# Sums of the weights on TensorE, both signs finished by VectorE instead of GpSimd

**Profiler page.** The page is one execution under the profiler, slowest core; times in us unless marked ns, Lnnn a source line. Parts: engine busy times, 40 slices in busy tenths (PEclk is TensorE's granted clock), DMA queues, the critical chain, the costliest instruction groups (busy, mean ns, idle before and its releaser), DMA issues.

```text
span 534.6 us, 8217 instructions
## 1 busy us (share of the span) xinstructions
PE 489.4 (92%) x2427; PEld 310.4 (58%) x2427; DVE 418.1 (78%) x811; ACT 241.1 (45%) x431; POOL 100.8 (19%) x99
## 2 busy tenths in 40 slices
PE   4975789959899979999999879999999999999997
PEld 3454657747678757787787534444444444444443
DVE  5742998749987659887777868888888888888886
ACT  2433435734446355532234444444444445554542
POOL 4021882047720067600000000000000000000000
PEclk9879779998799979999999999999999999999999
DMA  7443144322362313332221023433444444333333
GB/s 268 131 141 79 62 125 119 105 79 62 96 183 77 74 35 79 79 79 63 75 51 34 16 28 83 94 86 91 93 93 93 93 93 93 88 82 83 84 83 106
DMA packets 81555, 47.79 MB, mean 89 GB/s; under 512 B 50419, under 2 KB 74227, under 8 KB 81284
## 3 DMA queue, kind: packets, MB, share of 16 engines
q1 hardware_dynamic: 78916, 39.16, 29.8%
q10 hardware_dynamic: 2624, 8.46, 4.8%
HBM read 19.62 MB, written 8.39 MB: 52 GB/s over the span
## 4 chain that ended last, share of the span: by engine, by line
PE 76%; DVE 11%; issue 6%; ACT 3%; DMA 2%; POOL 1%; SPq 1%; POOLq 0%; DVEq 0%
PE ps L965 27%; PE ps L980 13%; PE ps L894 13%; PE ps L905 12%; PE ps L878 4%; DVE step L673 2%; DMA x_all<-in_enc 1%; PE ps L927 1%; PE ps L888 1%; PE ps L915 1%; PE ps L852 1%; PE ps L876 1%; DVE x1s L686 1%; DVE region L703 1%; DVE region L243 1%
## 5 line engine op out<-in xcount | busy, mean ns | idle before, releaser
L965 PE MATMUL ps<-up_q,zq_all 128*128 128x464 bf16 (+1 forms) x768 | 154.6, 357 | 2.6 <-DVE region L746 2.6
L965 PEld LDWEIGHTS ps<-up_q,zq_all 128*128 (+1 forms) x768 | 74.7, 98 | 77.8 <-issue 2.8
L905 PE MATMUL ps<-x1s,toep 128*128 128x512 f32 x288 | 85.2, 445 | 19.9 <-DVE x1s L686 19.8
L894 PE MATMUL ps<-weff,yT 128*128 128x512 f32 x384 | 102.1, 415 | 0.0
L894 PEld LDWEIGHTS ps<-weff,yT 128*128 128x128 f32 x384 | 74.9, 195 | 15.0
L980 PE MATMUL ps<-down_q,region 128*128 128x512 bf16 (+1 forms) x352 | 81.3, 379 | 0.7 <-DVE x_all L786 0.7
L538 ACT ACTIVATE region<-region,gst 128x1376 f32<-128x1376 f32 x31 | 44.7, 1442 | 80.0 <-DVE gst L761 80.0
L905 PEld LDWEIGHTS ps<-x1s,toep 128*128 128x128 f32 x288 | 57.8, 210 | 33.3 <-DVE x1s L686 20.6
L530 ACT ACTIVATE region<-ps,rowdeq 128x464 f32<-128x464 f32 (+1 forms) x96 | 58.6, 635 | 29.7 <-PE ps L965 29.6
L746 DVE SCALAR_TENSOR_TENSOR region<-ps,rowdeq,region 128x464 f32<-128x464 f32 (+1 forms) x96 | 66.2, 689 | 1.4
L749 DVE TENSOR_REDUCE gmax<-region 128x1 f32<-128x464 f32 (+1 forms) x96 | 60.5, 631 | 3.3
(11 more groups left out here) (129 smaller groups left out, 511.2 us busy)
## 6 DMA issues: line engine op xcount, KB each, us to landing
region<-in_x SPq DMA_DIRECT2D x32, 256.0 KB, 2.8
x1p<-x_all SPq DMA_DIRECT2D x128, 64.0 KB, 2.1
out<-x_all SPq DMA_DIRECT2D x56, 128.0 KB, 1.7
x_all<-in_fw ACTq DMA_DIRECT2D x8, 688.0 KB, 4.5
x_all<-in_fw ACTq DMA_DIRECT2D x5, 512.0 KB, 3.7
x_all<-in_fT SPq DMA_DIRECT2D x1, 1024.0 KB
x_all<-in_wbT SPq DMA_DIRECT2D x1, 1024.0 KB, 9.5
out<-x_all SPq DMA_DIRECT2D x4, 256.0 KB, 2.1
```

Of the source, the lines that this page charges most:

```text
L894: last = mm(o, yT[yn][:, r, :], weff[wn][:, r, :], start=False, stop=(r == PH - 1 and n == 2))
L905: last = mm(ps[:, 4 + d % 2, :], toep[wn][:, s0:s0 + PH, :].rearrange("p r c -> p (r c)"), x1s[xn][:, :, 1 + dq:1 + dq + Q], start=(dq == ...
L965: last = mm(ps[:, bank + half, 0:width], zq_all[:, t, r, :], up_q[half][:, r, c0:c0 + width], start=(r == 0), stop=(r == PH - 1))
```

**Starting point.**

| what | before |
|---|---|
| median of three runs | 535.61 us (535.34 to 535.78) |
| the profiled execution | 536.39 us, span in the trace 534.6 us |
| TensorE busy | 489.4 us (92%) |
| VectorE busy | 418.1 us (78%) |
| ScalarE busy | 241.1 us (45%) |
| GpSimd busy | 100.8 us (19%) |
| mean granted TensorE clock | 0.958 of full speed |

**Computes.**

```python
# x: (128, 32, 512) float32
x = x + first_ffn(first_cond(x, cond_128))       # folded into one 512x512 matrix
z = grouped_conv(x) + ctx                        # taps 9, 4 groups
def weight_quant(w):                             # three weights: 1376x512, 1376x512, 512x1376
    s = jnp.clip(jnp.mean(jnp.abs(w)), 1e-5, None)
    return jnp.clip(jnp.round(w / s), -1.0, 1.0) * s
def bitlinear(a, w):
    return act_quant(a) @ weight_quant(w).T      # act_quant: 8 bits, one scale per row
h = silu(bitlinear(z, w1)) * bitlinear(z, w3)
x = x + bitlinear(h, w2)
```

**Patch.** GpSimd does nothing more for the weights. The sum over partitions becomes a matmul with a 128x128 matrix of ones, inside the step's transpose of the row maxima; VectorE reduces its result and forms the mean, minus half and plus half at the end of a step. ScalarE forms `Relu(Sign(-w - half))`, and VectorE combines `(w > half) - that` in one operation per part, at the start of a step. The steps at which weights are summed and signed are shifted by one to three, the second and the third weight's mean have steps of their own, and the loops of TensorE and VectorE are unrolled around them.

```diff
-SUM_AT = (TILES, 7, 14)
-SIGN_AT = (2, 9, 17)
-WEIGHTS_END = SIGN_AT[2] + WPARTS
+SUM_AT = (TILES, 8, 16)
+MEAN_AT = (2, 10, 19)
+SIGN_AT = (3, 11, 20)
+WEIGHTS_END = 27
...
-            for w in range(3):
-
-                parts = weight_parts(w)
-                pool.wait_ge(w_abs, PH * w + len(parts))
-                link(nc.gpsimd.partition_all_reduce(wtot[:, w, :], wsum[:, w, :], P, bass.bass_isa.ReduceOp.add))
...
-                for i, (rows, src, dst, width) in enumerate(parts):
-                    link(nc.gpsimd.tensor_scalar(neg[0:rows, 0:width], src, whalf[0:rows, w:w + 1], None, ALU.is_lt))
-                    pool.wait_ge(w_above, PH * w + i + 1)
-                    link(nc.gpsimd.tensor_tensor(dst, dst, neg[0:rows, 0:width], ALU.subtract))
-                    nc.gpsimd.nop().then_inc(w_free, 1)
...
-                nc.scalar.activation(dst, src, ACT.Sign, bias=whalf[0:rows, w:w + 1]).then_inc(w_sign, 1)
+                nc.scalar.activation(dst, src, ACT.Sign, bias=whalf[0:rows, w:w + 1], scale=-1.0).then_inc(w_sign, 1)
...
+            def weight_mean(w):
+
+                dve.wait_ge(w_total_mm, w + 1)
+                V.tensor_reduce(wtot[:, w:w + 1], ps[:, 6, W_AT:W_AT + len(weight_parts(w))], AX.X,
+                                ALU.add).then_inc(w_total, 1)
...
+            def weight_ternary(t):
+
+                for w in range(3):
+                    i = t - SIGN_AT[w]
+                    if 0 <= i < len(weight_parts(w)):
+                        rows, src, dst, width = weight_parts(w)[i]
+                        dve.wait_ge(w_half, 3 * (w + 1))
+                        dve.wait_ge(w_below, PH * w + i + 1)
+                        V.scalar_tensor_tensor(dst, src, wabove[0:rows, w:w + 1], dst,
+                                               ALU.is_gt, ALU.subtract).then_inc(w_free, 1)
...
+            dve_step(0, 2, z=False, w=0)
+            for t in range(3, TILES - 1):
+                weight_ternary(t - 1)
                 if t >= STAGE0 and (t - STAGE0) % 2 == 0:
                     dve.wait_ge(w_free, 2 * PH + 1 + (t - STAGE0) // 2)
-                dve_step(0, t)
-
+                dve_step(0, t, w={MEAN_AT[1]: 1, MEAN_AT[2]: 2}.get(t))
...
+                if w is not None:
+                    parts = len(weight_parts(w))
+                    pe.wait_ge(w_abs, PH * w + parts)
+                    mm(ps[:, 6, W_AT:W_AT + parts], ones[:], wsum[:, w, 0:parts], start=True, stop=True).then_inc(w_total_mm, 1)
                 nc.tensor.transpose(ps[0:TB, 6, 0:P], zmax[:], ident[:]).then_inc(zmaxT_mm, 1)
```

More of the change, by code:

```diff
@@ L54 @@
 WPARTS = (HK + 1) // 2
-SUM_AT = (TILES, 7, 14)
-SIGN_AT = (2, 9, 17)
-WEIGHTS_END = SIGN_AT[2] + WPARTS
+SUM_AT = (TILES, 8, 16)
+MEAN_AT = (2, 10, 19)
+SIGN_AT = (3, 11, 20)
+WEIGHTS_END = 27
 STAGE0 = 21
+W_AT = 256
 def build(nc, x, cond_ops, cond_rows, expert_ops, wbT, enc, coefs, masks, fT, convw, fw1, fw3, fw2, out):
@@ L78, in build @@
         wsum = sb("wsum", [P, 3, WPARTS], FP32)
-        wtot = sb("wtot", [P, 3, WPARTS], FP32)
+        wtot = sb("wtot", [P, 3], FP32)
+        ones = sb("ones", [P, P], FP32)
         wmean = sb("wmean", [P, 3], FP32)
         whalf = sb("whalf", [P, 3], FP32)
+        wabove = sb("wabove", [P, 3], FP32)
         REGION = 9696
@@ L93, in build @@
         mixw = cut(TILES * P).rearrange("p (t c) -> p t c", t=TILES)
-        neg = cut(HID // 2).bitcast(BF16)
+        cut(HID // 2)
         xs = cut(U1 * H).rearrange("p (s r q) -> p s r q", s=U1, r=PH)
@@ L199, in build @@
         w_sign = sem("w_sign")
-        w_above = sem("w_above")
+        w_total_mm, w_total = sem("w_total_mm"), sem("w_total")
+        w_below = sem("w_below")
         w_free = sem("w_free")
@@ L348, in _ @@
             nc.gpsimd.memset(ones4[:], 1.0)
+            nc.gpsimd.memset(ones[:], 1.0)
             link(nc.gpsimd.memset(sel[:], 0.0))
@@ L423, in weight_sign, with weight_below @@
                 if i == 0:
-                    act.wait_ge(w_half, w + 1)
-                nc.scalar.activation(dst, src, ACT.Sign, bias=whalf[0:rows, w:w + 1]).then_inc(w_sign, 1)
-            def weight_above(w, i):
+                    act.wait_ge(w_half, 3 * (w + 1))
+                nc.scalar.activation(dst, src, ACT.Sign, bias=whalf[0:rows, w:w + 1], scale=-1.0).then_inc(w_sign, 1)
+            def weight_below(w, i):
                 dst = weight_parts(w)[i][2]
                 act.wait_ge(w_sign, PH * w + i + 1)
-                nc.scalar.activation(dst, dst, ACT.Relu).then_inc(w_above, 1)
+                nc.scalar.activation(dst, dst, ACT.Relu).then_inc(w_below, 1)
                 if w < 2 and i:
@@ L495, in weight_share @@
                         if second:
-                            weight_above(w, i)
+                            weight_below(w, i)
                         else:
@@ L704, in quantise_z, with dve_step @@
                                 MAGIC, MAGIC, ALU.add, ALU.subtract).then_inc(zqn_done, 1)
-            def dve_step(k, d, b=True, a=True, c=True, q=True, z=True):
+            def weight_mean(w):
+                dve.wait_ge(w_total_mm, w + 1)
+                V.tensor_reduce(wtot[:, w:w + 1], ps[:, 6, W_AT:W_AT + len(weight_parts(w))], AX.X,
+                                ALU.add).then_inc(w_total, 1)
+                dve.wait_ge(w_total, w + 1)
+                V.tensor_scalar(wmean[:, w:w + 1], wtot[:, w:w + 1], 1.0 / (H * HID), EPS,
+                                ALU.mult, ALU.max).then_inc(w_half, 1)
+                V.tensor_scalar(whalf[:, w:w + 1], wtot[:, w:w + 1], -0.5 / (H * HID), -0.5 * EPS,
+                                ALU.mult, ALU.min).then_inc(w_half, 1)
+                V.tensor_scalar(wabove[:, w:w + 1], wtot[:, w:w + 1], 0.5 / (H * HID), 0.5 * EPS,
+                                ALU.mult, ALU.max).then_inc(w_half, 1)
+            def weight_ternary(t):
[7 more added lines that the diff above has]
+                                               ALU.is_gt, ALU.subtract).then_inc(w_free, 1)
+            def dve_step(k, d, b=True, a=True, c=True, q=True, z=True, w=None):
                 if q:
@@ L719, in dve_step @@
                     row_scale(k, d - 2)
+                if w is not None:
+                    weight_mean(w)
             dve_step(0, 0, c=False, q=False, z=False)
@@ L916, in transpose_q, with transpose_max @@
                 last.then_inc(zqT_mm, 1)
-            def transpose_max(k, d):
+            def transpose_max(k, d, w=None):
                 t = 4 * k + d
                 pe.wait_ge(zmax_done, t + 1)
+                if w is not None:
+                    parts = len(weight_parts(w))
+                    pe.wait_ge(w_abs, PH * w + parts)
+                    mm(ps[:, 6, W_AT:W_AT + parts], ones[:], wsum[:, w, 0:parts], start=True, stop=True).then_inc(w_total_mm, 1)
                 nc.tensor.transpose(ps[0:TB, 6, 0:P], zmax[:], ident[:]).then_inc(zmaxT_mm, 1)
@@ L929, in spread_scale, with pe_step @@
                                     ident[0:TB, 0:TB]).then_inc(srep_mm, 1)
-            def pe_step(k, d, c=True, q=True, z=True, tq=True):
+            def pe_step(k, d, c=True, q=True, z=True, tq=True, w=None):
                 ffn0(k, d)
@@ L936, in pe_step @@
                 if q:
-                    transpose_max(k, d - 2)
+                    transpose_max(k, d - 2, w)
                 mix(k, d + 1)
@@ L947, in _ @@
             pe_step(0, 1, q=False, z=False, tq=False)
-            pe_step(0, 2, z=False, tq=False)
+            pe_step(0, 2, z=False, tq=False, w=0)
             pe_step(0, 3, tq=False)
-            with pe.Fori(0, TILES // U1 - 2) as k:
+            with pe.Fori(0, 1) as k:
+                for u in range(U1):
+                    pe_step(k, u + U1)
+            for t in range(8, 12):
+                pe_step(0, t, w=1 if t == MEAN_AT[1] else None)
+            with pe.Fori(2, 3) as k:
+                for u in range(U1):
+                    pe_step(k, u + U1)
+            for t in range(16, 20):
+                pe_step(0, t, w=2 if t == MEAN_AT[2] else None)
+            with pe.Fori(4, TILES // U1 - 2) as k:
                 for u in range(U1):
```

**Outcome.** Faster: a run takes 6.3% less time than it did.

| what | before | after |
|---|---|---|
| median | 535.69 us (535.34 to 536.13) | 501.98 us (501.13 to 503.27) |
| ratio after to before | | 0.937, 95% interval 0.935 to 0.939 |
| the profiled execution, span | 536.39 us, 534.6 us | 501.98 us, 500.2 us |
| mean granted TensorE clock | 0.958 | 0.986 |

A forecast was written before the change was run, and what follows sets the result against it. The prediction took TensorE to bound the undisturbed first stage at 7.12 us a step. Its sum was 535.6 - 28.7 - 9 + 7.1 = 505 us; it predicted 504.5 us, between 499 and 511 us.

The forecast's parts named there:

- TensorE sets the pace at 7.12 us a step: First stage: where nothing disturbs it TensorE bounds the step; the chain's last two products start 7.12 us apart.
- The excess over that pace: First stage: time beyond 7.12 us a step, 28.7 us from tile 3 to 31 and about 9 us before, all removed.
- The three stops behind GpSimd's sum: First-stage chain: held 7.35, 6.84 and 6.74 us by GpSimd's sum over partitions, as ScalarE waits for half the mean.
- seem to cost VectorE time too: First stage, between stops: some small VectorE operations take about 3.5 us instead of 0.2 us while GpSimd compares a part.
- The sums become a small matmul, and the mean is ready a step before ScalarE asks: First stage, weight means: with this the change takes all the excess away, 28.7 us and about 9 us.
- VectorE's added operation: First stage, ahead of row maxima: about 1.6 us on 1376 columns, costing 5.6 us over 14 steps; three means add 1.5 us.
- The second stage stays as it is: Second stage: no change in its time.
- The way to the other side: First stage: added operation delays maxima, mixing and convolution, about 2.8 us in each of 14 steps, ending at 538 us; slower 0.02.

**Why the prediction was right.**

The time was forecast as 504.5 us (the prediction's sum gives 505.0), and 501.98 us was measured.

**The main cause.** GpSimd's sweeps over the weights (the compare and the subtraction of each part) held VectorE, and with it TensorE; and ScalarE asked for the mean of a weight before it was ready. The change ends both, and each of the two alone keeps most of the lost time. Without the sweeps, but with the mean asked for as early as before, the kernel took 524.8 us, and three steps of 14 to 16 us stayed. With the sweeps, but with the sums on TensorE and the mean asked for one to three steps later, it took 530.3 us. Without the sweeps and with the later steps it took 502.0 us with the sums on TensorE, and 501.5 us with the sums on GpSimd. That the sweeps need no waiting to cost time is shown by the full change with sweeps on GpSimd whose result nobody reads: 538.0 us, beside 536.7 us for the kernel before. The contention alone takes back the whole gain, with no wait for a result of these sweeps in the first stage.

**TensorE sets the pace at 7.12 us a step: right.** The forecast read it from the last two products before; it is the same after the change, 14.24 us for two steps.

**The excess over that pace: right in size.** The prediction added up the time that the first stage took beyond 7.12 us a step, and took all of it as the gain: 28.7 us in the 28 steps from tile 3 on, and 9 us before them. Ahead of tile 3 9.5 us came out, and of the 28.7 us all but the 2.1 us that the 28 steps still lie over the pace (201.4 us instead of 199.4 us).

**The three stops behind GpSimd's sum as the main thing: wrong as a cause.** A stop is a wait of about 7 us in the chain, while ScalarE waits for half of the mean. The prediction put the stops first and said of the sweeps only that they "seem to cost VectorE time too". The sum came out all the same, because it counted the whole excess without dividing it, and the change ends both; as far as the cause goes that was luck, for the same reasoning, put to moving the sums alone, gave about 512 us. With the sums moved to TensorE and the signs left on GpSimd, the stops vanished and the kernel still took 530.3 us, ratio 0.989 to before. For the first two weights the time came straight back as steps of 12 to 16 us, in which VectorE operations of 0.2 to 0.4 us last up to 3.5 us, until GpSimd's operation ends; only the third weight's stop was a clear gain. So what a stop costs can't be added to what the sweeps cost: moving the sums alone, with the later steps, cut the excess over the pace from tile 2 to tile 30 by 8.4 us, moving the signs alone by 13.0 us, 21.4 us together, while the full change cut it by 36.1 us.

**"The sums become a small matmul, and the mean is ready a step before ScalarE asks": half right.** The mean is ready in time, but the matmul isn't why. With the sum left on GpSimd, 7.3 us long, and only asked for later, the kernel took 501.5 us, the same as with the matmul. Whether the matmul would have done without the later steps was not tried.

**VectorE's added operation: right in length, too dear per step.** For the operation on 1376 columns 1.6 us was forecast and 1.634 us measured. (Scaling 689 ns for 464 columns straight would give 2.04 us; the two lengths after the change, 1634 ns for 1376 columns and 1267 ns for 1024, come out as 1.04 ns a column and 0.2 us fixed.) The cost was set at 0.4 us for each of 14 steps and 0.5 us for each of three means, 7.1 us. Steps with 1376 columns take 7.32 us, 0.20 us over the pace; the four operations of a mean take about 0.15 us each, and the steps with the second and the third mean take 0.2 us more than in the kernel with the sum back on GpSimd (7.35 and 7.27 us instead of 7.17 and 7.08 us); the 28 steps from tile 3 on lie 2.1 us over the pace together. This is the mis-sized term, 5.0 us too high. With 0.5 us more from ahead of tile 3 and 1.7 us lost in the second stage it makes up the 3.8 us between the forecast saving, 28.7 + 9 - 7.1 = 30.6 us, and the 34.4 us by which the span shrank. The estimate took VectorE's 1.02 us wait for the residual sum as the room, and added a delay of the maxima on top. The trace shows that the new operation fills that wait and VectorE's small ones, and hardly more. The room is now used up: executed twice, the operation cost 17.0 of its 20.1 us.

**"The second stage stays as it is": nearly.** It is 1.7 us longer after the change; its first group of 24 matmuls took 6.49 us where it had taken 4.81 us, at a lower granted clock.

**The way to the other side: not taken.** It had each step with the added operation lose about 2.8 us; none lost more than 0.3 us.

The Trainium skill, page "SBUF — State Buffer", section "Who interferes with whom", says that VectorE and GpSimd share one pair of memory ports as an exclusive lock, held for a whole instruction: VectorE needs it for copies and scalar operations in a two-port mode and for operations with two inputs in SBUF, the memory on the chip that they share, not for reductions. The traces agree with the pattern of operations. In the trace with the sums alone on TensorE, from 42 to 246 us, the scalar operation on 4x32 elements averages 842 ns instead of 169 ns, the rounding of z 850 ns instead of 427 ns, and the two-input difference of x 844 ns instead of 687 ns, while the row maxima (a reduction) stay at 676 to 680 ns and the difference that reads PSUM, where TensorE leaves its results, at 691 ns. Four of these rows, and then three of the full change's:

```profile
L684 DVE TENSOR_TENSOR x1s<-x1p,x1s 128x520 fp32r<-128x520 f32 x25 | 21.1, 844 | 0.0
L671 DVE TENSOR_SCALAR step<-mraw 4x32 f32<-4x32 f32 x24 | 20.2, 842 | 0.8
L701 DVE TENSOR_SCALAR region<-zs 128x512 bf16<-128x512 f32 x23 | 19.5, 850 | 0.0
L607 DVE TENSOR_TENSOR yT<-ps,yT 128x512 fp32r<-128x512 f32 x25 | 17.3, 691 | 0.9
```

```profile
L675 DVE TENSOR_TENSOR x1s<-x1p,x1s 128x520 fp32r<-128x520 f32 x28 | 19.2, 687 | 0.0
...
L692 DVE TENSOR_SCALAR region<-zs 128x512 bf16<-128x512 f32 x27 | 11.5, 427 | 0.0
...
L662 DVE TENSOR_SCALAR step<-mraw 4x32 f32<-4x32 f32 x28 | 4.7, 169 | 1.0
```

That a hold lasts the whole instruction agrees with the first two weights, where in that trace the held copies and scalar operations end within 0.3 us of GpSimd's, and not with the third weight's compares of 1024 columns, which free the 4x32 operation with 1.73 of their 2.87 us left; the measurement decides. Which ports are involved no run here shows.

**What to carry to other kernels.**

An engine that looks like a free helper can slow the one that it helps without any wait between them: look in the timeline for small operations that sometimes take many times their least, and see whose operation ends with them. A test that costs little is to run the helper's work with nobody using it. And when a chain stops for a result, try asking later before computing it faster; but a stop taken away is a gain only if nothing else in the same steps takes its place, so judge two repairs together as well as one by one.

**What the runs showed of the hardware.**

Which VectorE operations GpSimd holds goes by their kind and by where they read, and not by how large they are: an operation on 4x32 elements waited 3.48 us for a compare of 128x1376, while operations that read PSUM, the row maxima and the reciprocal on 4x32 elements (332 to 336 ns) kept their time to within 0.03 us in the four traces with sweeps. How long the hold lasts depends on GpSimd's operation too: under compares of 128x1024 the 4x32 operation took 0.84 us.

A hold can cost more than its own length. In one step of the kernel with the sums alone on TensorE, three held operations took 7.1 us more than their least, and the step took 15.98 us, 8.9 us over the pace. There TensorE was busy for 2.53 us of 8 us, its granted clock fell to 0.50, its lower level (1.2 GHz), and nine matmuls took 4.21 us instead of 2.38 us. The page "TensorE: Matmul & The Clock Gate" of the Trainium skill, section "What's actually happening", says that a clock gate sets TensorE's clock by how busy it has recently been; this row agrees.

The same pattern of work does not always get the same clock. At the start of the second stage the kernels before and after have TensorE busy for 2.3 us of 5 us. Windows of before, then of after, each with the group of 24 matmuls that falls into its second window. The columns of a window are its start and end, its length, the busy time of PE, PEld, DVE, ACT and POOL with their instructions, the granted clock, the share of the DMA engines and GB/s; those of the last line are start and length:

```profile
308.50:313.50 5.00, 2.35 (x15) 1.28 (x15) 2.43 (x8) 2.86 (x5) 0.19 (x1) 1.00 0.00 0
313.50:318.50 5.00, 4.27 (x23) 2.18 (x24) 4.15 (x9) 1.46 (x3) 0.19 (x1) 1.00 0.77 75
...
314.23 4.81 PE ps L965 x24
```

```profile
272.50:277.50 5.00, 2.27 (x15) 1.20 (x15) 2.53 (x8) 2.96 (x5) 0.19 (x1) 1.00 0.00 0
277.50:282.50 5.00, 4.37 (x14) 1.88 (x15) 4.06 (x9) 1.46 (x3) 0.19 (x1) 0.66 0.69 75
...
278.13 6.49 PE ps L988 x24
```

The second window has a clock of 1.00 before and 0.66 after. That is the 1.7 us of the second stage. In the kernel with the sum back on GpSimd, which has VectorE's new operation and the later steps too, the same group took 4.81 us, so these two do not bring the fall about by themselves. Why the clock fell in one and not in the other is open.
